# Slot attention's recurrent update in two-tile parts, and accumulation banks without a zero matmul

**Profile.** The page is one execution under the profiler, slowest core; times in us unless marked ns, Lnnn a source line. Parts: engine busy times, 40 slices in busy tenths (PEclk is TensorE's granted clock), DMA queues, the critical chain, the costliest instruction groups (busy, mean ns, idle before and its releaser), DMA issues.

```text
span 318.1 us, 5708 instructions
## 1 busy us (share of the span) xinstructions
PE 301.1 (95%) x2106; PEld 200.6 (63%) x2106; DVE 230.1 (72%) x638; ACT 144.1 (45%) x300; POOL 60.0 (19%) x84
## 2 busy tenths in 40 slices
PE   8899989999899999999999999999999998999983
PEld 3463444794435668888788356589789774676431
DVE  4984885768966478988866495474548578899985
ACT  0458255232556771543305728413444635666311
POOL 6222454316001000103003301010210411011210
PEclk9999999999999999999999999999999999999999
DMA  7960220003100000000000000000000000000002
GB/s 181 300 221 0 68 66 14 0 3 99 47 0 2 2 0 0 3 0 0 2 0 2 1 3 2 0 2 0 0 2 0 2 1 0 2 1 2 0 1 66
DMA packets 8976, 8.73 MB, mean 27 GB/s; under 512 B 3547, under 2 KB 6901, under 8 KB 8949
## 3 DMA queue, kind: packets, MB, share of 16 engines
q1 hardware_dynamic: 8949, 8.37, 8.9%
HBM read 7.84 MB, written 0.52 MB: 26 GB/s over the span
## 4 chain that ended last, share of the span: by engine, by line
PE 73%; DVE 18%; ACT 5%; issue 2%; DVEq 0%; ACTq 0%
PE psum L980 67%; DVE mx L1715 5%; PE psum L1074 2%; DVE wide L1878 2%; ACT wide L1382 2%; ACT wide L1516 1%; DVE xn L1895 1%; PE psum L1112 1%; DVE wide L1885 1%; DVE xn_t L1894 1%; PE psum L1168 1%; DVE wide L1884 1%; PE psum L1160 1%; DVE xn L1584 1%; ACT q L1382 1%
## 5 line engine op out<-in xcount | busy, mean ns | idle before, releaser
L918 POOL TENSOR_TENSOR nw<-mv,minus_half 128x2 f32<-128x2 f32 x32 | 22.4, 714 | 130.1 <-DVE mv L1578 130.0
L1715 DVE TENSOR_REDUCE mx<-psum 128x4 f32<-128x308 f32 x96 | 38.5, 469 | 6.0 <-PE psum L980 5.9
L1382 ACT ACTIVATE wide<-psum 128x512 f32<-128x512 f32 x72 | 36.9, 612 | 11.9 <-PE psum L980 11.5
L1382 ACT ACTIVATE q<-psum 128x512 f32<-128x512 f32 (+1 forms) x36 | 21.2, 595 | 39.1 <-PE psum L980 31.4
L980 PE MATMUL psum<-q_hi,first_hi 128*128 128x512 f32 (+1 forms) x68 | 30.6, 451 | 0.0
L980 PE MATMUL psum<-wide 78*128 78x386 f32 (+1 forms) x71 | 26.0, 501 | 2.7 <-DVE wide L1866 1.5
L980 PE MATMUL psum<-halves 128*128 128x512 bf16 x110 | 27.0, 379 | 0.0
L980 PE MATMUL psum<-q_lo,first_hi 128*128 128x512 f32 (+1 forms) x68 | 26.9, 395 | 0.0
L980 PE MATMUL psum<-q_hi,first_lo 128*128 128x512 f32 (+1 forms) x68 | 26.8, 394 | 0.0
L980 PEld LDWEIGHTS psum<-early,wide 128*128 128x128 f32 x192 | 24.4, 191 | 2.3 <-ACT wide L1382 0.5
L980 PE MATMUL psum<-early,wide 128*128 128x128 f32 x192 | 24.9, 276 | 0.1
(11 more groups left out here) (232 smaller groups left out, 555.4 us busy)
## 6 DMA issues: line engine op xcount, KB each, us to landing
early<-in_ffn SPq DMA_DIRECT2D x8, 256.0 KB, 3.0
w_attn<-in_attn SPq DMA_DIRECT2D x1, 640.0 KB, 7.7
w_attn<-in_attn SPq DMA_DIRECT2D x2, 288.0 KB, 6.9
x<-in_x SPq DMA_DIRECT2D x2, 256.0 KB, 3.5
w_ffn<-in_ffn SPq DMA_DIRECT2D x1, 512.0 KB, 7.0
early<-in_ffn SPq DMA_DIRECT2D x1, 512.0 KB, 3.7
out<-x SPq DMA_DIRECT2D x2, 256.0 KB, 2.3
rows<-in_rows SPq DMA_DIRECT2D x1, 468.0 KB, 6.5
```

The source lines that it names most:

```text
L918: G.tensor_tensor(nw[:, b, 2, tiles], mv[:, b, tiles, 1], minus_half[:, tiles], ALU.pow)\
L1382: A.activation(dst, banks.bank(*name)[0:rows_, 0:cols_], fn, **kw).then_inc(drained["act"], 1)
L1715: last = V.tensor_reduce(mx[:, b, t, lane_heads(g)], banks.bank("max", layer, b, t, g)[:, 0:GK].rearrange("p (h k) -> p h k", k=CTX), AX.X ...
```

**Old kernel.**

| what | value |
|---|---|
| median of 3 runs | 319.64 us (319.19 to 319.65) |
| profiled execution's own time | 319.92 us |
| its span in the profile | 318.1 us |
| PE busy | 301.1 us (95%), 2106 matmuls, fillers among them |
| DVE busy | 230.1 us (72%), 638 instructions |
| ACT busy | 144.1 us (45%), 300 instructions |
| POOL busy | 60.0 us (19%), 84 instructions |
| chain that ended last | PE 73%, DVE 18%, ACT 5%, issue 2% |

**Task.**

```python
for _ in range(NUM_ITERS):                      # 3
    sn = rmsnorm(slots, slot_norm_w)
    q = jnp.einsum('bkd,ed->bke', sn, Wq)
    scores = jnp.einsum('bkd,bmd->bkm', q, k_proj) * scale
    attn = jax.nn.softmax(scores, axis=-2)
    attn = attn / (jnp.sum(attn, axis=-1, keepdims=True) + EPS)
    updates = jnp.einsum('bkm,bmd->bkd', attn, v_proj)
    slots = gru_cell(updates, slots, gru_wi, gru_wh, gru_bi, gru_bh)
...
# gru_cell: r, z = sigmoid(ir + hr), sigmoid(iz + hz); n = tanh(inn + r * hn)
return (1.0 - z) * n + z * h
```

**Modification.** The DVE step `gru` of one token tile becomes `gru_pair` of two: two reciprocals, one link, then two sums. The passes behind it (`gru_r`, `gru_z`, `gru_end`, `slots_back`) and those ahead of the next iteration (`square`, `slots_turn`) are made in two parts of two tiles each, and the semaphores count parts. The zero matmul ahead of each feed-forward sum goes; its first product starts the bank instead. The offsets in `LATER`, and so the order of the work on every engine in the whole kernel, are all replaced (the numbers aren't shown). The GpSimd and scheduling helpers follow the same split and aren't shown in full.

```diff
-    def norm(stage, after=()):
+    def norm(stage, after=(), back=lambda h: []):
         for h in range(2):
-            step("norm", stage, h, after=list(after) + in_order("dve", "norm", stage, h),
+            step("norm", stage, h, after=list(after) + back(h) + in_order("dve", "norm", stage, h),
                  then={"pool": in_order("pool", "norm", stage, h)}, dve=0.65, pool=0.72)
         for h in range(2):
...
     def down(phase, c, chunks, after):
-        step(phase, c, after=after + in_order("pe", phase, c), pe=0.9 if c else 1.12,
+        step(phase, c, after=after + in_order("pe", phase, c), pe=0.9,
              **({"act": 0.5} if (phase, c) == ("down2", chunks - 1) else {}))
...
     for it in range(ITERS):
-        new = [at("dve", "gru_end", it - 1) if it else at("dve", "norm_end", 6, 1)]
-        step("square", it, after=new, act=1.1, pool=1.25)
-        step("slots_turn", it, after=new, pe=0.44, act=0.5)
-        step("slot_products", it, after=[at("act", "slots_turn", it), prepared("dve", "slots_in", 3)],
-             then={"dve": [at("pool", "square", it)]}, pe=0.98, dve=0.39)
+        for h in range(T // 2):
+            new = [at("dve", "gru_end", it - 1, h) if it else at("dve", "norm_end", 6, h)]
+            step("square", it, h, after=new + in_order("act", "square", it, h), act=0.56, pool=0.97)
+            step("slots_turn", it, h, after=new + in_order("act", "slots_turn", it, h), pe=0.24, act=0.32)
+        step("slot_products", it, after=[at("act", "slots_turn", it, 1), prepared("dve", "slots_in", 3)],
+             then={"dve": [at("pool", "square", it, 1)]}, pe=0.98, dve=0.39)
         step("slot_scores", it, after=[at("dve", "slot_products", it)], then={"act": [at("pool", "slot_rows")]},
              pe=0.44, dve=0.6, act=0.6)
         for i in range(3):
             reader = "act" if i < 2 else "dve"
-            step("hidden", it, i, after=[at("act", "slots_turn", it), prepared("act", "slots_in", 4)]
+            step("hidden", it, i, after=[at("act", "slots_turn", it, 1), prepared("act", "slots_in", 4)]
                  + in_order("pe", "hidden", it, i), then={"act": in_order("act", "hidden", it, i)}, pe=0.89,
                  **{reader: 0.54 if i < 2 else 0.6})
         step("slot_inverse", it, after=[at("act", "slot_scores", it), prepared("act", "slots_in", 3)], dve=0.57)
         for t in range(T):
-            step("gru", it, t, after=[at("dve", "slot_inverse", it)] + in_order("pe", "gru", it, t),
-                 then={"dve": [at("act", "hidden", it, 1), at("dve", "hidden", it, 2)] + in_order("dve", "gru", it, t)},
-                 pe=0.65, dve=0.73)
-        step("gru_r", it, after=[at("dve", "gru", it, T - 1)], act=0.53, dve=1.33)
-        step("gru_z", it, after=[at("dve", "gru", it, T - 1)], act=1.28, dve=0.6)
-        step("gru_end", it, after=[at("dve", "gru_r", it)], then={"dve": [at("dve", "gru_z", it)]}, act=0.53, dve=1.33)
-    step("slots_back", after=[at("dve", "gru_end", ITERS - 1)], dve=0.65)
-    norm(7, [at("dve", "slots_back")])
+            step("gru", it, t, after=[at("dve", "slot_inverse", it)] + in_order("pe", "gru", it, t), pe=0.65)
+        for i in range(T // 2):
+            step("gru_pair", it, i, after=[at("pe", "gru", it, 2 * i + 1), at("act", "hidden", it, 1), at("dve", "hidden", it, 2)]
+                 + in_order("dve", "gru_pair", it, i), dve=1.25)
+        for h in range(T // 2):
+            pair_in = [at("dve", "gru_pair", it, h)]
+            step("gru_r", it, h, after=pair_in + in_order("act", "gru_r", it, h), then={"dve": in_order("dve", "gru_r", it, h)},
+                 act=0.32, dve=0.73)
+            step("gru_z", it, h, after=pair_in + in_order("act", "gru_z", it, h), then={"dve": in_order("dve", "gru_z", it, h)},
+                 act=0.74, dve=0.34)
+            step("gru_end", it, h, after=[at("dve", "gru_r", it, h)] + in_order("act", "gru_end", it, h),
+                 then={"dve": [at("dve", "gru_z", it, h)] + in_order("dve", "gru_end", it, h)}, act=0.32, dve=0.73)
+    for h in range(T // 2):
+        step("slots_back", h, after=[at("dve", "gru_end", ITERS - 1, h)] + in_order("dve", "slots_back", h), dve=0.4)
+    norm(7, back=lambda h: [at("dve", "slots_back", h)])
...
             def add_chunk(bk, weights, i, n, source, at_, b, last):
 
                 pe.wait_ge(*banks.emptied(source, b, i))
-                if i == 0:
-                    mm(bk, zeros16[:, :], halves[:, 0:S], stop=False)
-                by_tokens(bk, wide[0:n, b, at_, :], weights[0:n, i * D:(i + 1) * D], last)
-
-            def by_tokens(bk, source, weights, last):
+                by_tokens(bk, wide[0:n, b, at_, :], weights[0:n, i * D:(i + 1) * D], last, i == 0)
+
+            def by_tokens(bk, source, weights, last, first=False):
 
                 for t in range(T):
-                    done = mm(bk[:, t * P:(t + 1) * P], source[:, t * P:(t + 1) * P], weights, start=False,
+                    done = mm(bk[:, t * P:(t + 1) * P], source[:, t * P:(t + 1) * P], weights, start=first and t == 0,
                               stop=last and t == T - 1)
                 if last:
                     done.then_inc(filled, 1)
...
-            def slots_turn(b, it):
-                bk = start_unit("slots_t", it, b)
-                for t in range(T):
+            def slots_turn(b, it, h):
+                bk = start_unit("slots_t", it, b, h)
+                if it:
+                    pe.wait_ge(slots_ready[b], 2 * it + h - 1)
+                for t in pair(h):
                     if it == 0:
                         pe.wait_ge(xn_ready[b], T * 6 + t + 1)
-                    elif t == 0:
-                        pe.wait_ge(slots_ready[b], it)
                     last = nc.tensor.transpose(bk[:, t * P:(t + 1) * P], slots[:, b, t, :], ident)
                 last.then_inc(filled, 1)
...
-            def square(b, it):
+            def square(b, it, h):
                 if it == 0:
                     act.wait_ge(*banks.full("y", 5, b))
-                    act.wait_ge(xn_ready[b], T * 7)
+                    act.wait_ge(xn_ready[b], T * 6 + 2 * h + 2)
                 else:
-                    act.wait_ge(slots_ready[b], it)
-                for t in range(T):
+                    act.wait_ge(slots_ready[b], 2 * it + h - 1)
+                for t in pair(h):
                     last = A.activation(sq[:, b, t, :], slots[:, b, t, :], ACT.Square, accum_out=nw[:, b, 1, t:t + 1])
                 last.then_inc(sq_ready[b], 1)
 
-            def slots_turn(b, it):
-                empty(slots_t[:, b, :], ACT.Copy, ("slots_t", it, b))
+            def slots_turn(b, it, h):
+                at_ = slice(2 * h * P, (2 * h + 2) * P)
+                act.wait_ge(*banks.full("slots_t", it, b, h))
+                A.activation(slots_t[:, b, at_], banks.bank("slots_t", it, b, h)[:, at_], ACT.Copy).then_inc(drained["act"], 1)
...
-            def gru(b, it, t):
-
-                u = banks.bank("u", it, b, t)
-                inverse = route_s[:, b, 1, t:t + 1]
-                if t == 0:
+            def gru_pair(b, it, i):
+
+                def sums(t):
+                    return route_s[:, b, 1, t:t + 1]
+
+                if i == 0:
                     dve.wait_ge(*banks.emptied("hidden", it, b, 1))
                     dve.wait_ge(*banks.emptied("hidden", it, b, 2))
-                dve.wait_ge(*banks.full("u", it, b, t))
-                link(V.reciprocal(inverse, u[:, 3 * D:3 * D + 1]))
-                V.scalar_tensor_tensor(gates[:, b, t, :], u[:, 0:3 * D], inverse, gates_h[:, b, t, :], ALU.mult, ALU.add)\
-                 .then_inc(drained["dve"], 1)
-
-            def gru_r(b, it):
-
-                dve.wait_ge(r_ready[b], it + 1)
-                link(V.tensor_tensor(tr[:, b, :, :], tr[:, b, :, :], gates_h[:, b, :, 2 * D:3 * D], ALU.mult))
-                V.tensor_tensor(tr[:, b, :, :], tr[:, b, :, :], gates[:, b, :, 2 * D:3 * D], ALU.add)\
+                for t in pair(i):
+                    dve.wait_ge(*banks.full("u", it, b, t))
+                    last = V.reciprocal(sums(t), banks.bank("u", it, b, t)[:, 3 * D:3 * D + 1])
+                link(last)
+                for t in pair(i):
+                    V.scalar_tensor_tensor(gates[:, b, t, :], banks.bank("u", it, b, t)[:, 0:3 * D], sums(t),
+                                           gates_h[:, b, t, :], ALU.mult, ALU.add).then_inc(drained["dve"], 1)
+
+            def gru_r(b, it, h):
+                tiles = slice(2 * h, 2 * h + 2)
+                dve.wait_ge(r_ready[b], 2 * it + h + 1)
+                link(V.tensor_tensor(tr[:, b, tiles, :], tr[:, b, tiles, :], gates_h[:, b, tiles, 2 * D:3 * D], ALU.mult))
+                V.tensor_tensor(tr[:, b, tiles, :], tr[:, b, tiles, :], gates[:, b, tiles, 2 * D:3 * D], ALU.add)\
                  .then_inc(n_in_ready[b], 1)
 
-            def gru_z(b, it):
-                dve.wait_ge(z_ready[b], it + 1)
```

(87 more changed lines are left out.)

**Effect.** New time over old: 0.991, so faster.

The kernel takes 316.48 us (median of 4 runs, 316.12 to 317.1) against 319.41 us before (4 runs, 319.19 to 319.65). The ratio is 0.991, with a 95% interval of 0.989 to 0.993, so about 2.9 us are gone. The profiled execution took 317.1 us with a span of 315.3 us.

The account below looks back on a forecast made before the run. The prediction took PE to set the pace up to about 248 us and DVE behind that. It summed 319.6 - 1.5 - 2.0 + 1.3 = 317.4 us, between 315.2 and 320.2 us.

Parts of the forecast that it names:

- 1.5 us saved: Up to about 248 us, where PE sets the pace: eight zero matmuls go, 1.9 us, of which 1.5 us on the path.
- 1.3 us more work: Slot passes behind about 248 us: splitting adds 1.5 us of DVE work over six half-iterations, 1.3 us where DVE is full.
- 2.0 us of waits given back: Between 245 and 275 us and at the end: of 7.7 us that DVE idles, about 2 us come back through earlier parts.
- 0.7 us put down to the split: Slot iterations: the forecast's 2.0 us of DVE waits returned, set against its 1.3 us of added DVE work.
- The strongest way to the other side: New order fills DVE no better, split costs 1.5 us, ACT passes queue, PE's saving becomes waits: about 321 us; slower 0.19.

**Why the prediction was right in its time and wrong in part of its reasons.**

The time was forecast as 317.4 us and is 316.48; the direction and the range held. The sum had three terms, 1.5 us saved, 1.3 us more work and 2.0 us of waits given back. That it came within 1 us is partly luck: 0.7 us put down to the split, which gained nothing measurable, stands where an order that had no term brought 1.5 us.

**1.5 us from the eight zero matmuls that open the feed-forward sums: right.** With these alone taken out, and every other instruction in the old order, the kernel took 318.13 us instead of 319.43, a ratio of 0.9954, which is 1.5 us; put back into the changed kernel they cost 1.2 to 1.5 us. PE is the engine that sets the pace up to the first slot phase (busy 223.42 of 229.58 us in the kernel before), and in the traces that phase began 1.56 us earlier without them. The first product can start the bank itself: the Trainium skill, "PSUM — Partial Sum Buffer", section "The four PSUM rules", says that a starting matmul clears the written marks of its whole bank, on the partitions that it writes, and that later ones overwrite where the mark is clear. No run here shows those marks; the trace shows the time.

**1.3 us more of DVE work for the passes in two parts: right in size.** A pass of 256 elements came to a pitch of 0.34 us, or 0.45 where the next instruction waits for it, where 0.33 and 0.44 were reckoned. The whole of DVE's busy time is 231.4 us with the parts and 229.9 without them under the same new order ahead: 1.5 us more. On lengths, not pitches, the Trainium skill, "VectorE: DVE Perf Modes", section "The TRN2 errata — SBUF-src ops pay a fixed extra latency per instruction", gives (N + 151) / 0.96 ns for an fp32 addition of two tensors; the trace agrees, with 425 ns for 256 elements and 692 ns for 512.

**2.0 us of waits given back by the parts, so that the split gains 0.7 us net: wrong in the net.** With no part split, the zero matmuls gone, the new order up to the gates' sums of the first slot iteration, and the old order behind them, the kernel took 316.57 us, a ratio of 0.9906 (0.9893 to 0.9919), against 0.991 (0.989 to 0.993) for the changed kernel. The split gained nothing that can be measured: taken together, the two intervals leave room for 0.6 us gained to 0.9 us lost (an estimate, by the root of the summed squares of their half-widths), so the 0.7 us lies just outside. The waits came back about as forecast: from where the second half enters the slot attention, the parts saved DVE 1.97 us of idle time for 1.04 us more work. What the sum put at nothing is what the parts take from the other half. That half entered 0.69 us later, counted from the first half's entry, because PE turned the first half's slots for their next iteration, two tiles at a time, ahead of the last products of the second half's feed-forward, where it turned whole passes behind them. These turns push the last products back by 0.97 us, of which 0.28 had been gained since the first half's entry. It is the order made for the parts that places the turns there; whether another place would keep the gain was not run. With the old order up to the gates' sums, the split and its order were even worse than whole passes: 318.91 against 318.13 us.

**What the sum left out: the new order ahead of the slot iterations, worth 1.5 us.** The replaced offsets were treated as a risk and given no term. They changed the order of the 227 us before the first slot pass too. The kernel with the zero matmuls gone and the old order throughout has a ratio of 0.9954, the same work with the new order ahead 0.9906, which is 1.5 us; with the split passes behind, the same swap is worth 2.2 us (0.998 against 0.991). Without zero matmuls, the three kernels with the old order ahead reach the first half's slot entry after 6.15 to 6.80 us of idle PE, the three with the new one after 5.62 to 6.01.

So the main cause of the outcome is PE in the first 227 us: by the timed ratios 1.5 us from eight matmuls less and 1.5 us from another order of the same work, together about the 2.9 us measured. By the traces the new order brings the slot entry 1.2 us earlier on average, 0.8 us of it less idle time of PE. The slot attention, where the change has most of its lines, ended up where it was: 88.24 us from the first half's entry to the end, after 88.55. Which swaps within the new order make its 1.5 us was not isolated.

The strongest way to the other side, 321 us by an order that fits badly, was not far-fetched: with work and order that weren't made for each other, the split kernel in the old order took 322.15 us, and whole passes in the new order 323.74.

**What to carry to other kernels.**

Cut the span at a mark that both kernels reach, such as the first instruction of the stage that the change is meant for, and compare the two sides before any story: here 2.54 of the span's 2.85 us lay ahead of that stage. When a change comes with a re-made order, keep the order in one experiment and the work in the other; and because an order fits only its own work, swap it in a stretch where the work is the same. Splitting a pass can shorten the wait of the next engine, but it pays for that in busy time (here 1.5 us of DVE, 4.8 of ACT and 3.4 of POOL under the same new order ahead), and in a kernel that interleaves two halves an earlier part may push back the other half's work.

**What the runs showed of the hardware that was not expected.**

GpSimd's power of two columns takes 0.7 of the time of four. The groups of the kernel before and of the changed one, by line:

```profile
L948 POOL TENSOR_TENSOR nw<-nw,minus_half 128x4 f32<-128x4 f32 x6 | 6.0, 1007 | 0.5
```

```profile
L965 POOL TENSOR_TENSOR nw<-nw,minus_half 128x2 f32<-128x2 f32 x12 | 8.5, 706 | 1.0
```

Four columns take 1007 ns and two 706 ns, so the two parts together take 1.41 us. In the changed kernel DVE waits for it, by the waits view from 250 us to the end (total us, times, longest):

```profile
DVE wide L1862 <- POOL nw L965: 2.0, 1, 2.0
```

That looks like a price of the split, but it isn't one. The wait stands ahead of the second half's first pass that scales by this power. Here is that pass in DVE's timeline, of the changed kernel and of the kernel with whole passes behind the new order ahead (316.57 us):

```profile
252.94 0.48 DVE L1862 TENSOR_TENSOR wide<-psum,nw 128x308 f32<-128x308 f32 x1 [2.00 <-POOL nw L965]
```

```profile
252.20 0.48 DVE L1834 TENSOR_TENSOR wide<-psum,nw 128x308 f32<-128x308 f32 x1
```

Counted from the half's entry into the slot attention (249.95 and 248.70 us), the pass starts after 2.99 us with the parts and after 3.50 us without. The parts come sooner; DVE idles there because it has no other pass to make in the meantime, where the other kernel makes two between 250.83 and 252.12 us.

Also, equal work in an equal order is not equally early: the three kernels without zero matmuls and with the new order ahead reach the first half's slot entry at 227.04, 226.76 and 226.48 us. But they differ as much at the end of an early normalisation (61.76, 61.43 and 61.24 us), and from there to the slot entry they take 165.28, 165.33 and 165.24 us. So half a microsecond at a single mark of one trace means little, while a stretch between two marks behind the first 62 us agrees to 0.1 us. The shares of the gain above go by the timed ratios first.
